# A fused transformer block on eight cores: norm and last products by chunk, coarse products moved ahead in the attention

### What is the reference?

```python
xn = ln_c(x)                                   # (8, 16, 16, 96), over channels
# conv part: q, k, v of 16 windows (means of 4x4) and of the 256 tokens
attn = einsum(q_coarse, k_coarse) * scale      # per head, 16 x 16
idx = top_k(attn, 4)                           # windows kept per window and head
xo = softmax(attn) @ v_coarse                  # coarse output, 16 windows
yo = softmax(Qw @ K[idx].T * scale) @ V[idx]   # fine output, 256 tokens
z = 0.5 * (dwconv3x3(repeat(xo, 4)) + bias) + 0.5 * yo
x = x + pointwise(dwconv3x3(z) + bias)
# four experts, two kept per token
t = ln_t(x)
x = x + sum_e mix[e] * (gelu(t @ w1[e] + b1[e]) @ w2[e] + b2[e])
```

### What does the change do?

- The first norm's statistics, power and normalising go chunk by chunk; the chunks are turned into two banks (4 and 5, not 0), with a warming product between; the high part is copied by chunk. Warming products: one, not two, behind the power, one between the turns, one, not two, behind the pooling.
- The first projection's high product stands ahead of the coarse query and key products, and the coarse score product behind the low ones.
- The coarse exponential is taken ahead of the stacking copies; its transpose stands behind the second stack, its copy is on VectorE, and its product with the values stands ahead of the third scores. The mean of the pointwise weights is taken behind the stacking copies.
- The replication stands ahead of the last `scores_b`, the first weighing behind it, and the last maxima behind the coarse output's scaling.
- The bias product is over 96 rows (rows past the loaded ones zero), not 17, and stands behind the second turn by token.
- The last three units of the second expert layer go by chunk.

```diff
-B_PAD = 32
+B_PAD, B_FULL = 32, C
-        upb_sb = upb_all[0:B_ROWS, :]
+        upb_sb = sb("upb_sb", [B_FULL, B_ALL])
-        XT, POOLED, COARSE, VPROJ = 0, 1, 6, 7
+        XT, POOLED, COARSE, VPROJ = (4, 5), 1, 6, 7
...
# GpSimd
+            nc.gpsimd.memset(upb_sb[:, :], 0.0).then_inc(upb_zero, 1)
-            pool.wait_ge(eps_done, 1)
-            nc.gpsimd.tensor_tensor(rstd[:, :], var_eps[:, :], half_power[:, :], ALU.pow).then_inc(rstd_done, 1)
+            for c in range(CHUNKS):
+                pool.wait_ge(eps_done, c + 1)
+                nc.gpsimd.tensor_tensor(rstd[:, c:c + 1], var_eps[:, c:c + 1], half_power[:, c:c + 1], ALU.pow).then_inc(rstd_done, 1)
...
# ScalarE
-            act.wait_ge(xt_psum, CHUNKS)
-            nc.scalar.activation(t_hi[:, :], bank(XT)[0:C, 0:TOK], ACT.Copy).then_inc(t_split, 1)
+            for c in range(CHUNKS):
+                act.wait_ge(xt_psum, c + 1)
+                nc.scalar.activation(t_hi[:, P * c:P * c + P], bank(XT[c])[0:C, 0:P], ACT.Copy).then_inc(t_split, 1)
...
             rounded(0)
             rounded(1)
-            act.wait_ge(small_in, 16)
-            nc.scalar.activation(pw_part[:, :], pw_sb, ...).then_inc(pw_mean_done, 1)
+            act.wait_ge(top_neg_done, 1)
+            nc.scalar.activation(ec[:, :], ..., ACT.Exp, ...).then_inc(ec_done, 1)
             stacked(0)
             ...
             stacked(3)
-            act.wait_ge(top_neg_done, 1)
-            nc.scalar.activation(ec[:, :], ..., ACT.Exp, ...).then_inc(ec_done, 1)
-            exps(0)
-            exps(1)
-            act.wait_ge(ecT_psum, 1)
-            nc.scalar.activation(ecT[:, :], bank(COARSE)[0:NWIN, 0:P], ACT.Copy).then_inc(ecT_done, 1)
-            for h in range(2, HEADS - 2):
+            act.wait_ge(small_in, 16)
+            nc.scalar.activation(pw_part[:, :], pw_sb, ...).then_inc(pw_mean_done, 1)
+            for h in range(HEADS - 2):
                 exps(h)
...
# VectorE
+            dve.wait_ge(ecT_psum, 1)
+            nc.vector.tensor_copy(ecT[:, :], bank(COARSE)[0:NWIN, 0:P]).then_inc(ecT_done, 1)
-            for t in range(PAIRS):
+            for t in range(PAIRS - 1):
                 maxima(2 * t, 2)
             ...  # reciprocal of ec_sum, xo_diag
+            maxima(HEADS - 2, 2)
...
# TensorE
             pool_chunk(0)
             turn_chunk(0)
+            keep_warm(WARM_TURN, WARM_FIRST)
             turn_chunk(1)
...
+            pe.wait_ge(t_split, CHUNKS)
+            project(0, w_hi, t_hi, first=True)
             ...  # coarse query and key products
-            pe.wait_ge(t_split, 1)
-            project(0, w_hi, t_hi, first=True)
             pe.wait_ge(w_parts, 2)
             project(0, w_lo, t_hi)
+            pe.wait_ge(t_parts, 1)
+            project(0, w_hi, t_lo)
             ...  # coarse score product
-            pe.wait_ge(t_parts, 1)
-            project(0, w_hi, t_lo)
...
             stack(1)
+            pe.wait_ge(ec_done, 1)
+            nc.tensor.transpose(bank(COARSE)[0:NWIN, 0:P], ec[:, :], ident).then_inc(ecT_psum, 1)
             stack(2)
             scores_a(0)
             stack(3)
             scores_a(1)
+            ...  # ecT @ vc, which stood behind scores_b(1)
             scores_a(2)
             scores_b(0)
-            ...  # the transpose of ec
             scores_b(1)
-            ...  # ecT @ vc
             scores_a(3)
             scores_b(2)
-            weigh(0, 0)
-            weigh(0, 1)
+            ...  # the two replication products
             scores_b(3)
-            ...  # the two replication products
+            weigh(0, 0)
+            weigh(0, 1)
             weigh(1, 0)
             weigh(1, 1)
             by_token(0)
-            by_token(1)
             ...  # up_a product
+            by_token(1)
             ...  # bias product
...
-            for n in range(2, UNITS + LAG):
+            for n in range(2, UNITS):
                 ...
+            for n, c in ((UNITS - 3, 0), (UNITS - 2, 0), (UNITS - 3, 1), (UNITS - 1, 0), (UNITS - 2, 1), (UNITS - 1, 1)):
+                down(n, (c,))
```

More of the change, by code:

```diff
@@ L53 @@
 ACT_STEP = (1, 7)
-WARM_START, WARM_EPS, WARM_RSTD, WARM_HEAD, WARM_MAP, WARM_NORM, WARM_NORM_LAST, WARM_ROUND = 9, 2, 2, 2, 1, 5, 2, 1
+WARM_START, WARM_EPS, WARM_RSTD, WARM_TURN, WARM_HEAD, WARM_MAP, WARM_NORM, WARM_NORM_LAST, WARM_ROUND = 9, 2, 1, 1, 1, 1, 5, 2, 1
 TAPS_A = P // NWIN
@@ L98, in metaformer_image @@
         upc_sb = sb("upc_sb", [P, U_ALL])
-        upb_all = sb("upb_sb", [B_PAD, B_ALL])
-        upb_sb = upb_all[0:B_ROWS, :]
+        upb_sb = sb("upb_sb", [B_FULL, B_ALL])
         wts = sb("wts", [C, 3 * C])
@@ L199, in metaformer_image @@
         w1_in, w2_in, b2_in = sem("w1_in"), sem("w2_in"), sem("b2_in")
+        upb_zero = sem("upb_zero")
         pow_set, pool_set, dve_set, coarse_set = sem("pow_set"), sem("pool_set"), sem("dve_set"), sem("coarse_set")
@@ L232, in natural, with by_chunk @@
             return wts[:, C * n:C * n + C].rearrange("c (g m) -> c g m", g=GROUPS).unsqueeze(2).to_broadcast([C, GROUPS, 2, GROW])
+        turned = ps[0:C, XT[0]:XT[0] + CHUNKS, 0:P]
+        def by_chunk(t):
+            return t[:, :].rearrange("d (c p) -> d c p", c=CHUNKS)
         def both_parts(w, n):
@@ L246, in _ @@
             sp.dma_start(upc_sb[:, :], upc).then_inc(upc_in, 16)
-            sp.dma_start(upb_all[:, :], upb).then_inc(upb_in, 16)
+            sp.wait_ge(upb_zero, 1)
+            sp.dma_start(upb_sb[0:B_PAD, :], upb).then_inc(upb_in, 16)
             sp.dma_start(w1_all[:, :, :], w1.rearrange("c (n m) -> c n m", n=UNITS)).then_inc(w1_in, 16)
@@ L323, in _ @@
             act.wait_ge(t_parts, 1)
-            nc.scalar.activation(t_all[:, :], bank(XT)[0:C, 0:TOK], ACT.Copy).then_inc(t_copied, 1)
+            nc.scalar.activation(by_chunk(t_all), turned, ACT.Copy).then_inc(t_copied, 1)
             def rounded(g):
@@ L344, in _ @@
             rounded(1)
-            act.wait_ge(small_in, 16)
-            nc.scalar.activation(pw_part[:, :], pw_sb, ACT.Copy, scale=1.0 / C, accum_out=pw_mid[:, C:C + 1]).then_inc(pw_mean_done, 1)
+            act.wait_ge(top_neg_done, 1)
+            nc.scalar.activation(ec[:, :], bank(COARSE)[:, SC_AT:SC_AT + NWIN], ACT.Exp, bias=top_neg[:, 0:1], scale=COARSE_SCALE,
+                                 accum_out=ec_sum[:, 0:1]).then_inc(ec_done, 1)
             stacked(0)
@@ L351, in _ @@
             stacked(3)
-            act.wait_ge(top_neg_done, 1)
-            nc.scalar.activation(ec[:, :], bank(COARSE)[:, SC_AT:SC_AT + NWIN], ACT.Exp, bias=top_neg[:, 0:1], scale=COARSE_SCALE,
-                                 accum_out=ec_sum[:, 0:1]).then_inc(ec_done, 1)
-            exps(0)
-            exps(1)
-            act.wait_ge(ecT_psum, 1)
-            nc.scalar.activation(ecT[:, :], bank(COARSE)[0:NWIN, 0:P], ACT.Copy).then_inc(ecT_done, 1)
-            for h in range(2, HEADS - 2):
+            act.wait_ge(small_in, 16)
+            nc.scalar.activation(pw_part[:, :], pw_sb, ACT.Copy, scale=1.0 / C, accum_out=pw_mid[:, C:C + 1]).then_inc(pw_mean_done, 1)
+            for h in range(HEADS - 2):
                 exps(h)
@@ L402, in _ @@
             nc.vector.memset(t2_lo[C:C + 1, :].bitcast(F32), 0.0).then_inc(dve_set, 1)
+            dve.wait_ge(x_in, 32)
             for c in range(CHUNKS):
-                dve.wait_ge(x_in, 32)
                 nc.vector.bn_stats(stats[:, c, :], xs[:, c, :]).then_inc(stats_done, 1)
-            for c in range(CHUNKS):
                 dve.wait_ge(stats_done, c + 1)
                 nc.vector.bn_aggr(mean_var[:, c, :], stats[:, c, :]).then_inc(aggr_done, 1)
-            dve.wait_ge(aggr_done, CHUNKS)
-            nc.vector.tensor_scalar(var_eps[:, :], mean_var[:, :, 1], LN1_EPS, None, ALU.add).then_inc(eps_done, 1)
+                dve.wait_ge(aggr_done, c + 1)
+                nc.vector.tensor_scalar(var_eps[:, c:c + 1], mean_var[:, c, 1:2], LN1_EPS, None, ALU.add).then_inc(eps_done, 1)
             def low_weights(n, split):
@@ L416, in low_weights @@
                 nc.vector.tensor_tensor(both_parts(w_lo, n), natural(n), both_parts(w_hi, n).bitcast(F32), ALU.subtract).then_inc(w_parts, 1)
-            dve.wait_ge(rstd_done, 1)
             for c in range(CHUNKS):
+                dve.wait_ge(rstd_done, c + 1)
                 nc.vector.tensor_scalar(xn[:, c, :], xs[:, c, :], mean_var[:, c, 0:1], rstd[:, c:c + 1],
@@ L426, in _ @@
             nc.vector.tensor_copy(pooled[:, :], bank(POOLED)[0:C, 0:NWIN]).then_inc(pooled_done, 1)
-            dve.wait_ge(t_split, 1)
-            nc.vector.tensor_tensor(t_lo[:, :], bank(XT)[0:C, 0:TOK], t_hi[:, :].bitcast(F32), ALU.subtract).then_inc(t_parts, 1)
+            dve.wait_ge(t_split, CHUNKS)
+            nc.vector.tensor_tensor(by_chunk(t_lo), turned, by_chunk(t_hi).bitcast(F32), ALU.subtract).then_inc(t_parts, 1)
             dve.wait_ge(qc_psum, 1)
@@ L453, in low_parts @@
```

(36 more changed lines are left out.)

### What does the profiler show before the change?

One profiled execution on the slowest core, in us unless ns is written; L12 is line 12 of the kernel. 1 busy time (PEld: TensorE's weight loads), 2 busy tenths in 40 slices (PEclk: granted clock), 3 DMA queues, 4 the chain that ended last, 5 costly groups with the idle time before them and its releaser, 6 DMA issues.

```text
span 43.5 us, 840 instructions; the slowest of 8 cores (42.8 to 43.5 us)
## 1 busy us (share of the span) xinstructions
PE 39.4 (91%) x284; PEld 28.3 (65%) x285; DVE 25.3 (58%) x98; ACT 19.3 (44%) x49; POOL 17.2 (39%) x35
## 2 busy tenths in 40 slices
PE   2999999999997998999998999999999999999600
PEld 1422157997774766747334679944899999999400
DVE  2845293578959970860427079884730588997400
ACT  0094503457687099090931049604576635533000
POOL 5900529940899999996000000064019300000000
PEclk9999999999999999999999999999999999999999
DMA  0097689999920000000000000000000000000011
GB/s 0 13 181 174 121 210 269 282 260 233 370 86 0 0 0 0 15 0 0 0 0 0 0 0 8 0 0 0 0 15 0 0 0 0 0 0 0 0 45 45
DMA packets 1715, 2.53 MB, mean 58 GB/s; under 512 B 480, under 2 KB 1472, under 8 KB 1712
## 3 DMA queue, kind: packets, MB, share of 16 engines
q1 hardware_dynamic: 1520, 2.33, 19.8%
q10 hardware_dynamic: 192, 0.16, 2.2%
HBM read 2.39 MB, written 0.10 MB: 57 GB/s over the span
## 4 chain that ended last, share of the span: by engine, by line
PE 84%; ACT 7%; DVE 2%; issue 1%
PE ps L621 18%; PE ps L843 12%; PE ps L800 6%; PE ps L724 5%; PE ps L709 5%; PE ps L831 4%; ACT probs L338 4%; PE ps L651 4%; PE ps L834 3%; PE ps L832 3%; PE ps L658 3%; PE ps L715 3%; PE ps L699 3%; PE ps L783 1%; ACT kq_st L333 1%; PE ps L779 1%
## 5 line engine op out<-in xcount | busy, mean ns | idle before, releaser
L621 PE MATMUL ps<-const-bfloat16-1.0 128*128 128x512 bf16 x23 | 8.6, 518 | 0.8 <-PEq L957 0.8
L843 PE MATMUL ps<-w_sb,hid 128*128 128x96 f32 x48 | 6.6, 269 | 0.0
L843 PEld LDWEIGHTS ps<-w_sb,hid 128*128 128x128 f32 x48 | 6.1, 191 | 0.0
L389 ACT ACTIVATE hid<-ps 128x256 f32<-128x256 f32 x12 | 4.5, 384 | 3.7 <-PE ps L834 3.7
L338 ACT ACTIVATE probs<-ps 128x512 f32<-128x512 f32 (+1 forms) x10 | 4.4, 510 | 3.5 <-PE ps L715 3.5
L468 DVE TENSOR_REDUCE row_max<-ps 128x4 fp32r<-128x1024 f32 x4 | 4.7, 1220 | 2.1 <-PE ps L699 2.1
L621 PEld LDWEIGHTS ps<-const-bfloat16-1.0 128*128 128x128 bf16 x24 | 2.7, 125 | 4.6 <-issue 2.7
L299 POOL TENSOR_TENSOR rstd<-var_eps,half_power 128x1 f32<-128x1 f32 x2 | 1.2, 604 | 8.3 <-DVE squares L530 8.2
L831 PE MATMUL ps<-t_hi,w_hi 97*128 97x256 f32 x12 | 4.2, 352 | 0.0
L296 POOL TENSOR_TENSOR w_lo<-w_sb,w_hi 97x384 fp32r<-97x384 f32 x4 | 4.0, 1004 | 0.3
L832 PE MATMUL ps<-t_hi,w_lo 97*128 97x256 f32 x12 | 3.3, 280 | 0.0
(11 more groups left out here) (154 smaller groups left out, 77.2 us busy)
## 6 DMA issues: line engine op xcount, KB each, us to landing
w_sb<-in_w SPq DMA_DIRECT2D x1, 672.0 KB, 7.0
w_sb<-in_w SPq DMA_DIRECT2D x1, 576.0 KB, 7.8
upc_sb<-in_upc SPq DMA_DIRECT2D x1, 248.0 KB, 5.1
b_sb<-in_b SPq DMA_DIRECT2D x1, 192.0 KB, 7.8
choose_b<-in_choose SPq DMA_DIRECT2D x1, 112.0 KB, 4.5
wts<-in_qkv ACTq DMA_DIRECT2D x1, 108.0 KB, 3.5
small_sb<-in_small SPq DMA_DIRECT2D x1, 103.7 KB, 4.3
out<-acc SPq DMA_DIRECT2D x2, 48.0 KB, 1.6
```

What stands on the lines that cost most here:

```text
L389: nc.scalar.activation(hid[:, n, :], bank(UP[n % len(UP)])[:, 0:TOK], ACT.Gelu).then_inc(hid_done, 1)
L621: nc.tensor.matmul(bank(k)[:, 0:blocks * P], ones(P), ones(blocks * P), start=True, stop=True)
L843: ins = nc.tensor.matmul(bank(Y[e][c])[:, C * c:C * c + C], hid[:, n, P * c:P * c + P], w2_sb[:, n, :], start=(j == 0 and (c == 0 or Y[e][ ...
```

### What were the times without the change?

| | before |
|---|---|
| median of 3 runs | 45.38 us (45.13 to 45.67) |
| the profiled execution: time / span | 45.32 us / 43.5 us |
| TensorE busy | 39.4 us (91%) |
| VectorE busy | 25.3 us (58%) |
| ScalarE busy | 19.3 us (44%) |
| GpSimd busy | 17.2 us (39%) |
| chain of waits, share of TensorE | 84% |
| chain of waits, share of ScalarE / VectorE | 7% / 2% |

### What was expected?

TensorE was taken as the bound, with only its stops to win: 0.2 (head) + 0.5 + 0.4 (scores) + 0.4 + 0.1 (combination) + 0.2 (tail) = 1.8 us, from 45.38 to 43.58, named 43.6 us; range 43.0 to 44.4 us.

### Faster or slower?

The edit saved 3.5% of the run time.

| | before | after |
|---|---|---|
| median | 45.34 us (45.13 to 45.67, 4 runs) | 43.77 us (43.63 to 43.90, 4 runs) |
| ratio, 95% interval | | 0.9647 (0.958 to 0.9714) |
| span of the slowest core | 43.5 us | 41.8 us |
| TensorE busy | 39.4 us (91%) | 38.2 us (91%) |
| VectorE busy | 25.3 us (58%) | 26.3 us (63%) |

The kernel became 1.57 us faster, inside the forecast range of 43.0 to 44.4 us. (The median of before has one more run in it than the one shown ahead.) Only fast runs are compared: of the four runs of the kernel with its head put back, one at 44.54 us was in the slower state and is left out.

What follows compares the result with a forecast made beforehand.

Steps and rivals of the forecast that it cites:

- Coarse products ahead of the third scores: Scores: coarse value product (0.46 us, after 0.20 us of waiting) moves into the 0.25 us stop; with its transpose, 0.5 us gained.
- First weighing behind the last scores: Scores: weighing covers the last exponentials (0.66 us on the chain), moving the replication costs nothing new; 0.4 us gained.
- The head by chunk: Head: half the copy comes earlier and the projection no longer waits behind the coarse products; 0.2 us gained.
- The combination: Combination: one product fills the 0.39 us wait for the second weighed copy, 0.4 us; padding the bias product, 0.1 us.
- The tail: Tail: finishing chunk 0 first lets the first of two stores issue earlier, the second perhaps 0.2 us sooner.
- The strongest way to the other side: Last scores and start: VectorE's late release and TensorE's slow early products lose some 2 us against the sum, giving 45.6 us.

### Why was the prediction right, and where it was not?

The kernel went from 45.34 to 43.77 us, 1.57 us faster, where 1.8 us and 43.6 us were forecast. The main cause is the new place of the coarse value product: with it put back alone the kernel took 44.63 us, and the stretch from the first subtracted scores (`scores_b`) to VectorE's copy of the combined output, z, 10.45 in place of 9.61 us. That the sum came near is in part luck: the coarse products' term was 0.23 us too small, the head's 0.3 us and the combination's 0.2 us too large. ("The stretch" below is the one just named; the first stack is the product that lays the projected rows out for the scores.)

- **Coarse products ahead of the third scores, forecast 0.5 us: right in kind, too small.** The stretch shrinks by 0.84 us, read with the move undone in the changed kernel, and by 0.85 us with the move alone done in the old one. The forecast took the product's 0.46 us and 0.20 us of waiting. It lacked 0.20 us of the fourth scores: they take 0.43 us on the chain of waits behind the product of 16 rows, and 0.23 us directly behind the second subtracted scores, where their weight loads run 0.12 us ahead of them. Between stack and subtracted scores 0.12 us is given back, for the product (0.39 us on the chain) is longer than the stop of 0.25 us that it fills; that leaves 0.73 us.
- **First weighing behind the last scores, forecast 0.4 us: right in size, but this step's reason failed.** With it put back, the time is 44.11 us (0.34 us more) and the stretch 0.35 us longer. The forecast held that the weighing would cover the last exponentials, and that moving the replication costs nothing new. The last exponentials are as much in the way as ever: the later half of the second weighing starts 0.05 us after the last of them ends, and 2.46 us after the last scores' first product, in the kernel before and in the changed one. What shrank is what stands ahead of the last scores: the first weighing, 1.00 us on the chain, made place for the replication, 0.66 us (the forecast took 0.3 us), which is 0.34 us. That the size came out is luck. Behind the last scores the replication would have stood beside the exponentials; that place, with the weighing also behind, wasn't tried. VectorE released the last scores in time: its last maxima ended at 17.98 us, and the last scores' first product started at 18.29 us.
- **The head by chunk, forecast 0.2 us: this step failed.** The prediction held that an earlier copy, and a projection that no longer waits behind the coarse products, bring the rest forward. The projection does start 0.48 us sooner after the image's arrival (3.01 against 3.49 us), but the first stack comes 0.58 us later behind it (3.35 against 2.77 us). With the old head in the changed kernel the time was 43.82 us, ratio 0.966 (0.959 to 0.9731), no different from 0.9647. What stands in its place: the coarse products were not in the way, they fed VectorE's choice of windows, behind which VectorE makes the low parts (the rests left by rounding) that the stack needs. Put behind the projection's products on TensorE, they put VectorE on the chain. With only their order put back, on the one core that waited for the image, the first stack came 6.14 us after the image against 6.36 us (6.26 us with the old head), and the VectorE pieces left the chain. The chunked norm by itself is worth about 0.1 us there.
- **The combination, forecast 0.4 us for the order and 0.1 us for the padding: the sum of 0.5 us was too large and its split wrong.** The two gave about 0.3 us together, and each by itself gives all of it: with the old order and the padding the stretch was 9.57 us, with the new order and 17 rows 9.61 us, with both 9.61 us. From the last weighing's end to the copy of z it takes 2.62 us with neither, and 2.28, 2.33 and 2.33 us in these three. The wait of 0.39 us was filled, but in the new order VectorE's division and scaling of the second half (0.22 and 0.27 us) became the chain's last pieces. The padding was counted as a shorter product (0.17 us of 0.60); it also lets the weights of the next product load early (0.62 to 0.44 us). The Trainium skill, page "TensorE: Matmul & The Clock Gate", section "Step-by-step: what each phase is for", says that TensorE pulls a weight load ahead of products in flight where their row groups don't conflict or the load goes to the background buffer. By that rule the traces agree for 96 rows, whose load ran 0.21 us ahead of its product; with 17 rows no load ran ahead. Which part of the rule the 17 rows fall under isn't shown.
- **The tail, forecast 0.2 us: right.** The first store's issue comes 15.74 us after the copy of z, against 15.98 us, and the span, which the second store ends, 18.12 against 18.37 us. The second store no longer queues behind the first: it is issued 16.19 us after the copy of z, against 16.37 us. The first store's distance is 15.73 to 15.77 us in every kernel with the chunked last products, with the changed and the old head alike, and 15.98 us in the old kernel with only the coarse move. That rests on traces; undoing the tail alone wasn't tried.

The terms as measured, with the head on cores that waited for the image: head +0.10, coarse move -0.73, weighing -0.35, combination -0.30, tail -0.24, together -1.52 us. About 0.07 us of the head's +0.10 belongs to it only beside the coarse move, which puts a VectorE instruction of 0.06 us ahead of the low parts.

The strongest way to the other side was that VectorE releases the last scores late and that TensorE's slow early stretch reaches into real work, for 2 us. The first did not happen. The second did on the slowest core, but no more than before: there the two turns of the chunks took 0.34 us of the chain after and 0.32 us before, against 0.25 us on a core that was past it, so about 0.1 us in both. What costs more is that this core's chain starts with the warming products themselves, 12 in 5.28 us (13 in 5.81 us before): its projection starts 3.71 us after the image's arrival, not 3.01 us (4.01 and 3.49 us before).

### What carries over to other kernels?

A small product can cost more than its own time: it brings the wait for the engine that copies its input, and here it slowed the product behind it as well. Give that copy to an engine that is idle at the time, and put the product into a stop that is there anyway. Where a helper engine's work follows the last products of a stage, count what stands ahead of those products, even if the chain of waits doesn't name the helper. Before a product is brought forward on the bound engine, look at who waits for the one it overtakes: a helper engine's long chain of small steps wants its input first. And when two edits fill the same stop, undo each alone before crediting either.

### What was not expected of the hardware?

- A product over 17 rows was slower than one over 96 rows of the same width, 0.60 against 0.43 us for the pair of instructions, and slowed the next one too, 0.62 against 0.44 us; in the weight-load rows neither load ran ahead of its product. The same scores over 64 rows took 0.43 us behind a product over 16 rows and 0.23 us behind other scores over 64 rows, with their loads 0.12 us ahead there. Products over 96 and 128 rows behind one another did not show this; which numbers of rows do, and why, was not tested by itself.
- One program on eight cores keeps its inner stretches within about 0.03 us from core to core, while the start differs: the first stack came between 9.73 and 10.51 us in the changed kernel, by the arrival of image and weights and by when TensorE's warming products went from 0.43 to 0.22 us each (the granted clock reads 1.00 in both). Effects of 0.1 us can be read from such stretches where times, 0.3 us apart from run to run in the changed kernel, can't show them.
